# A five-engine kernel of four conditionings and four mixture layers: new order of calls, 128-row bias products, 38 half-size fillers

## The edit

The bias operand and the ones it is multiplied with get 128 rows (the added rows hold zeros). A filler is 256 columns wide in place of 512, and there are 38 in place of 30. The lists of calls of all five engines are written anew; of TensorE's, the first part and a stretch of the middle are shown, of the others only the list of loads. Waits of `base` for a free bank are passed to it, and `up_scaled`, which may now stand ahead of `gate_scaled`, has a wait of its own for the gated product.

```diff
-        ones = sb("ones", [BIASK, H], fp32r)
+        ones = sb("ones", [P, P], fp32r)
...
-        bias_in = {MLPS[m]: sb(f"bias_in{MLPS[m]}", [BIASK, TILES * P], fp32r) for m in TURNED}
+        bias_in = {MLPS[m]: sb(f"bias_in{MLPS[m]}", [P, TILES * P], fp32r) for m in TURNED}
...
+            load_piece(0)
+            load_networks(0)
             load_group(0)
-            load_networks(0)
-            load_piece(0)
+            load_networks(1)
+            load_kernels(0)
+            load_map()
             load_group(1)
-            load_networks(1)
+            load_context()
+            load_group(2)
+            load_piece(1)
             load_x(0)
-            load_piece(1)
-            load_group(2)
-            load_kernels(0)
             load_piece(2)
+            load_piece(3)
             load_group(3)
-            load_context()
-            load_piece(3)
+            load_piece(4)
+            load_x(1)
             load_group(4)
-            load_x(1)
-            load_piece(4)
+            load_first_bias()
+            load_kernels(1)
+            load_piece(5)
+            load_piece(6)
             load_group(5)
-            load_piece(5)
-            load_first_bias()
-            load_map()
             load_group(6)
-            load_piece(6)
-            load_kernels(1)
+            load_x(2)
+            load_piece(7)
             load_group(7)
-            load_piece(7)
-            load_x(2)
+            load_piece(8)
             load_group(8)
-            load_piece(8)
             load_group(9)
-            load_piece(9)
             load_group(10)
             load_x(3)
+            load_piece(9)
+            load_group(11)
             load_piece(10)
-            load_group(11)
+            load_group(12)
+            load_group(13)
+            load_rows()
+            load_group(14)
             load_piece(11)
-            load_group(12)
-            load_rows()
-            load_group(13)
             load_piece(12)
-            load_group(14)
             load_piece(13)
+            load_piece(14)
+            load_piece(15)
             scales_to_dram()
-            load_piece(14)
             scales_to_rows()
-            load_piece(15)
...
             def mixed_bias_high(i):
                 act.wait_ge(mb_ok, i + 1)
-                s.activation(bias_in[MLPS[TURNED[i]]][:, :], bias_terms, ACT.Copy).then_inc(mb_hi_ok, 1)
+                act.wait_ge(zero_ok, 3 + i)
+                s.activation(bias_in[MLPS[TURNED[i]]][0:BIASK, :], bias_terms, ACT.Copy).then_inc(mb_hi_ok, 1)
...
+                for m in TURNED:
+                    v.memset(bias_in[MLPS[m]][:, :].bitcast(fp32), 0.0).then_inc(zero_ok, 1)
...
             def up_scaled(c, t):
+                if c >= 2:
+                    after(dve, h_ok, t, NCH, c - 1)
+                else:
+                    after(dve, h_ok, t - 1, NCH, c + 3)
                 after(dve, u_mm, t, NCH, c + 1)
                 v.tensor_tensor(gu[:, c % 2, 1, :], bank["U"][:, 0:ICH],
...
                 for _ in range(n):
-                    mm(bank["X2"][:, :].rearrange("p (a n) -> p a n", n=P), ident_b[:, :],
-                       ident_b[:, None, :].broadcast_to((P, H // P, P)), start=True, stop=True)
+                    mm(bank["X2"][:, 0:2 * P].rearrange("p (a n) -> p a n", n=P), ident_b[:, :],
+                       ident_b[:, None, :].broadcast_to((P, 2, P)), start=True, stop=True)
...
-                mm(condbank[l][:, :].rearrange("p (k n) -> p k n", k=KH), ones[:, 0:P],
-                   bias_in[l][:, t * P:(t + 1) * P][:, None, :].broadcast_to((BIASK, KH, P)), start=True, stop=False)
+                mm(condbank[l][:, :].rearrange("p (k n) -> p k n", k=KH), ones[:, :],
+                   bias_in[l][:, t * P:(t + 1) * P][:, None, :].broadcast_to((P, KH, P)), start=True, stop=False)
...
-            def base(l, t, k):
+            def base(l, t, k, free=None):
 
                 if k == 0:
                     if t == 0:
                         pe.wait_ge(w_lo_ok, base_pieces[l])
                     after(pe, c_lo_ok[l], t)
-
-                    if l < 3:
-                        after(pe, x_ok[l], t - 1)
-                    elif t < 2:
-                        after(pe, x_ok[t], TILES - 1)
-                    else:
-                        after(pe, x_ok[3], t - 2)
-                    if l < 2 and t == 0:
-                        pe.wait_ge(bd_ok, l + 1)
+                    freed(free)
...
-            warm_up(6)
+            warm_up(8)
             networks_first(0, free=None)
+            warm_up(2)
             networks_second(0, free=(net_act[0], 0, 1))
+            warm_up(2)
             attention_logits(0, free=(net_act[0], 0, 2))
+            warm_up(2)
+            networks_first(1, free=(att_dve[0], 0, 1))
+            turn_attention(0, free=None)
+            warm_up(4)
+            context(free=None)
+            repeat_attention(0, free=(att_dve[0], 0, 6))
             turn_weights(0, 0)
-            warm_up(3)
-            networks_first(1, free=(att_dve[0], 0, 1))
-            warm_up(2)
             networks_second(1, free=(net_act[1], 0, 2))
-            warm_up(3)
+            warm_up(4)
             attention_logits(1, free=(net_act[1], 0, 4))
-            warm_up(7)
+            mix_first(0, free=None)
+            warm_up(16)
+            cond_turned(0, 0, free=(att_dve[1], 0, 1))
             turn_weights(0, 1)
-            turn_attention(0, free=None)
-            warm_up(2)
             turn_weights(1, 0)
-            repeat_attention(0, free=(att_dve[0], 0, 6))
-            warm_up(2)
-            mix_first(0)
-            warm_up(4)
             turn_attention(1, free=(diag0_ok, 0, 2))
+            repeat_attention(1, free=(att_dve[1], 0, 8))
+            mix_first(1, free=(ctx_ok, 0))
             turn_weights(1, 1)
-            context()
-            warm_up(1)
-            cond_turned(0, 0, free=(att_dve[1], 0, 1))
             turn_weights(2, 0)
-            turn_weights(2, 1)
-            repeat_attention(1, free=(att_dve[1], 0, 8))
-            mix_first(1)
-            turn_weights(3, 0)
             hidden_logits(0, 0, free=(rep_ok, 0, 2))
-            base(0, 0, 0)
-            turn_weights(3, 1)
+            base(0, 0, 0, free=(bd_ok, 0, 1))
             base(0, 0, 1)
             cond_turned(0, 1, free=(c_lo_ok[0], 0))
             turn_hidden(0, 0, free=(rt[0], 0, RT, 2))
...
+            base(1, 0, 3)
             turn_weights(10, 0)
-            base(1, 0, 2)
+            turn_hidden(1, 0, free=(rt[1], 0, RT, 2))
             turn_weights(10, 1)
-            turn_convolved(1, free=(c_lo_ok[1], 0))
-            base(1, 0, 3)
             base(0, 2, 3)
+            experts(0, 2)
             turn_weights(11, 0)
-            experts(0, 2)
-            turn_hidden(1, 0, free=(rt[1], 0, RT, 2))
+            cond_turned(0, 3, free=(c_lo_ok[1], 1))
             turn_weights(11, 1)
-            cond_turned(0, 3, free=(c_lo_ok[1], 1))
+            turn_weights(11, 2)
+            turn_weights(12, 0)
+            experts(1, 0)
             turn_x(2, free=(cz_ok, 1))
             hidden_logits(1, 1, free=(hwt_lo_ok[1], 0))
-            turn_weights(11, 2)
-            experts(1, 0)
-            turn_weights(12, 0)
+            turn_weights(12, 1)
+            turn_weights(12, 2)
+            base(0, 3, 0, free=(x_ok[0], 2))
             turn_phases(2, free=(xt_ok, 2))
-            turn_weights(12, 1)
-            base(0, 3, 0)
-            turn_weights(12, 2)
+            hidden_logits(0, 3, free=(rt[1], 1, RT, 2))
+            base(1, 1, 0, free=(x_ok[1], 0))
+            base(1, 1, 1)
...
```

More of the change, by code:

```diff
@@ L756, in _ @@
             networks_first_out(0)
+            split_high(0)
+            networks_second_out(0)
+            warm_exp()
+            attention_exps(0)
             scale_weights(0)
[L758 to L760 removed]
             networks_first_out(1)
+            mixed_bias_high(0)
+            networks_second_out(1)
             scale_weights(1)
[L763 to L764 removed]
             split_high(1)
[L766 removed]
@@ L767, in _ @@
-            keep_weights(0, 1)
-            scale_weights(2)
             attention_exps(1)
             split_high(2)
-            mixed_bias_high(0)
+            context_out()
+            input_high(0, 0)
+            split_high(3)
+            scale_weights(2)
+            keep_weights(0, 0)
+            keep_weights(0, 1)
             keep_weights(1, 0)
             keep_weights(1, 1)
-            context_out()
-            split_high(3)
-            input_high(0, 0)
+            logits_low(0, 0)
@@ L777, in _ @@
+            exps(0, 0)
+            split_high(4)
+            keep_weights(2, 0)
             scale_weights(3)
-            keep_weights(2, 0)
-            split_high(4)
+            hidden_high(0, 0)
+            input_high(0, 1)
+            scale_weights(4)
             keep_weights(2, 1)
-            logits_low(0, 0)
             keep_weights(3, 0)
```

(123 more changed lines are left out.)

314 lines of the change are left out of this document (152 added, 162 removed).

## The computation

```python
def C0_C2_C3(x, emb, W0, b0, W1, b1, W2, b2, weight, bias_k):
    h = gelu(gelu(emb @ W0 + b0) @ W1 + b1)
    att = softmax(h @ W2 + b2)                       # 8 shares a sample
    agg_w = einsum('bk,koi->boi', att, weight)       # a 32x32 matrix a sample
    return einsum('boi,bih->boh', agg_w, x) + (att @ bias_k)[:, :, None]

def C1(x, c, weight, c_weight, bias):                # 9 taps, 4 groups
    return conv(x, weight, padding=4, groups=4) + (c @ c_weight.T)[:, :, None] + bias

def F0_F1_F3(x):                                     # 8 experts of rank 16
    w = gates(x @ W_router.T)                        # the two largest (0, 1) or all, mapped (3)
    return x @ W.T + b + einsum('bner,eor->bno', (x @ A) * w, B) * scaling

def F2(x):                                           # 8-bit values, inner width 1376
    q, s = quant(rmsnorm(x) * rmsnorm_weight)
    h = silu(q @ quant(Wg)) * (q @ quant(Wu))        # with their scales
    return quant(h) @ quant(Wd)

for C, F in stages:
    x = x + F(C(x))
```

## Where the time went without the edit

| | before |
|---|---|
| times of the executions | 169.14, 169.4, 174.24 us |
| span of the slowest core in the profiled execution (core 3) | 168.1 us |
| spans of the eight cores | 161.0 to 168.1 us |
| TensorE busy (matmuls) | 149.2 us, 89% |
| VectorE, ScalarE, GpSimd busy | 123.6, 103.4, 76.5 us |
| chain of waits: TensorE, VectorE, DMA, issue | 41%, 24%, 12%, 11% |
| read from device memory | 18.13 MB |

### Its profile

The page is one execution under the profiler, slowest core; times in us unless marked ns, Lnnn a source line. Parts: engine busy times, 40 slices in busy tenths (PEclk is TensorE's granted clock), DMA queues, the critical chain, the costliest instruction groups (busy, mean ns, idle before and its releaser), DMA issues.

```text
span 168.1 us, 2939 instructions; the slowest of 8 cores (161.0 to 168.1 us)
## 1 busy us (share of the span) xinstructions
PE 149.2 (89%) x892; PEld 102.1 (61%) x892; DVE 123.6 (74%) x389; ACT 103.4 (62%) x230; POOL 76.5 (46%) x85
## 2 busy tenths in 40 slices
PE   4369989889999998299899699999998999999992
PEld 1134458667788877277577377665675666667761
DVE  3353789999959973098988579989979887746561
ACT  3238378459688788177873656389385947771220
POOL 5150586924991700653871335164726457143300
PEclk9955799999999999879999999999999999999999
DMA  6899597998668796940479000000000000010031
GB/s 134 212 268 295 174 209 237 279 300 213 187 177 194 208 93 111 342 162 0 86 163 296 2 0 2 2 4 0 0 0 4 0 0 0 0 68 0 0 125 62
DMA packets 11672, 19.37 MB, mean 115 GB/s; under 512 B 1799, under 2 KB 4169, under 8 KB 11657
## 3 DMA queue, kind: packets, MB, share of 16 engines
q1 hardware_dynamic: 11657, 19.19, 42.5%
HBM read 18.13 MB, written 1.06 MB: 114 GB/s over the span
## 4 chain that ended last, share of the span: by engine, by line
PE 41%; DVE 24%; DMA 12%; issue 11%; ACT 4%; SPq 4%; POOL 3%; DVEq 0%; POOLq 0%; ACTq 0%
DMA wgu_s<-in_wd 5%; DMA gu<-in_b 4%; PE X L1466 4%; PE X L1713 3%; PE U L1681 3%; PE G L1681 3%; PE X L1568 3%; DVE wam L979 3%; DMA b2row<-in_b 2%; PE HB L1628 2%; PE YB L294 2%; DVE down_am L979 2%; PE YA L294 2%; PE YB L296 2%; DVE wscale L990 2%
## 5 line engine op out<-in xcount | busy, mean ns | idle before, releaser
L487 POOL TENSOR_TENSOR x<-x,bias 128x512 f32<-128x512 f32 x12 | 15.5, 1296 | 17.5 <-DMA router_b<-in_router_b 10.4
L500 POOL TENSOR_TENSOR late<-gu 128x344 f32<-128x344 f32 x16 | 14.7, 919 | 15.5 <-ACT gu L733 10.2
L451 POOL TENSOR_TENSOR w_both<-gu,w_both 128x648 fp32r<-128x648 f32 (+1 forms) x8 | 12.7, 1592 | 8.5 <-ACT w_both L627 8.5
L1466 PE MATMUL X<-ident_b 128*128 128x512 bf16 x30 | 12.3, 548 | 2.1 <-DVE ident_b L958 2.1
L1681 PE MATMUL G<-wgu,q_t 128*128 128x344 bf16 x64 | 12.0, 309 | 0.9 <-DVE gu L1216 0.8
L1681 PE MATMUL U<-wgu,q_t 128*128 128x344 bf16 x64 | 12.1, 311 | 0.0
L1216 DVE TENSOR_TENSOR gu<-G,wgu_s 128x344 f32<-128x344 f32 x16 | 8.2, 510 | 4.9 <-PE G L1681 2.5
L294 PE MATMUL YB<-w_both,c_hi 128*128 128x512 f32 x24 | 11.5, 481 | 0.0
L1713 PE MATMUL X<-wd,q_t 128*128 128x512 bf16 (+1 forms) x44 | 11.4, 380 | 0.0
L294 PE MATMUL YA<-w_both,c_hi 128*128 128x512 f32 x24 | 11.4, 474 | 0.0
L979 DVE TENSOR_REDUCE wam<-late 128x1 f32<-128x512 f32 x12 | 7.6, 678 | 4.2 <-DMA late<-in_wgu 4.2
(11 more groups left out here) (236 smaller groups left out, 437.0 us busy)
## 6 DMA issues: line engine op xcount, KB each, us to landing
late<-in_wgu SPq DMA_DIRECT2D x12, 256.0 KB, 4.1
gu<-in_w SPq DMA_DIRECT2D x6, 324.0 KB, 6.5
wgu_s<-in_wgu SPq DMA_DIRECT2D x7, 256.0 KB, 5.5
wgu_s<-scales SPq DMA_DIRECT2D x4, 344.0 KB, 7.6
x<-in_x SPq DMA_DIRECT2D x4, 256.0 KB, 6.1
late<-in_wd SPq DMA_DIRECT2D x4, 256.0 KB, 6.9
gu<-in_b SPq DMA_DIRECT2D x3, 256.0 KB, 5.4
bias<-in_bias SPq DMA_DIRECT2D x3, 256.0 KB, 8.4
```

The source lines that it names most:

```text
L451: g.tensor_tensor(lo, wslot[n % WSLOTS][:, 0:w], hi.bitcast(fp32), ALU.subtract).then_inc(w_lo_ok, 1)
L487: g.tensor_tensor(x[:, t, :], x[:, t, :], bias[l][:, :], ALU.add).then_inc(xb_ok[l], 1)
L500: g.tensor_tensor(hh[t % 2][:, c * ICH:(c + 1) * ICH], gu[:, c % 2, 1, :], gu[:, c % 2, 0, :], ALU.mult).then_inc(h_ok, 1)
L1466: mm(bank["X2"][:, :].rearrange("p (a n) -> p a n", n=P), ident_b[:, :], ident_b[:, None, :].broadcast_to((P, H // P, P)), start=True, sto ...
```

## A guess before measuring

TensorE was taken to bound the kernel from about 20 us on. From 169.4 us, 1.5 (start), 1.2 (bias products) and 1.2 (starving) gave 165.5; about half a microsecond of new waits made 166.0 us, range 162.5 to 170.8.

## On the chip

The edit saved 3.7% of the run time.

| | before | after |
|---|---|---|
| median of the executions | 171.5 us (4; 169.14 to 174.24) | 164.32 us (4; 162.86 to 164.49) |
| ratio after / before | | 0.963, 95% interval 0.9556 to 0.9705 |
| profiled execution: its time, slowest core's span | -, 168.1 us | 164.34, 162.6 us |
| spans of the eight cores | 161.0 to 168.1 us | 153.9 to 162.6 us |
| first conditioning product, slowest / quickest core | 24.02 / 23.34 us | 22.01 / 19.77 us |

The time fell by 3.7%. Disturbed executions are left out of the ratio, which is why it isn't the quotient of the two medians. From the page of after: total line, busy time by engine, chain.

What follows compares the result with a forecast made beforehand.

Steps and rivals of the forecast that it cites:

- Start: First conditioning product, directly behind sixteen half-size fillers, should start 2 to 3 us sooner; counted as 1.5 us gained.
- What the weight loads can't feed as fast is lost again, so I count 1.5 us: Behind the conditioning's start: of 2 to 3 us sooner only 1.5 us counted, the weight loads limiting the rest.
- Bias products: Eight bias products with 128 rows in place of 40: four late ones no longer break TensorE's stream; together 1.2 us.
- 0.1 to 0.25 us for each of eight: Gain counted for each bias product on TensorE when it gets 128 rows in place of 40; together 1.2 us.
- 3.4 us of idle time for the product's weight load: At the 40-row bias product: its weight load waits 3.4 us of issue in seven cases.
- Starving: TensorE's waits for weight group 11 (3.7 us) and gu (0.8 us): reordered loads should save 1.2 us of 4.5.
- I count 1.2 us: Gain from loading group 11 and the last weight pieces sooner, though group 11's last turn has less TensorE work before it.
- five waits over 0.6 us: TensorE on the slowest core of the kernel before, after 60 us: only five waits over 0.6 us.
- Small new waits: Place not named: about half a microsecond of the summed gain goes back in new small waits.
- The strongest way to the other side: Lighter fillers leave TensorE at half rate beyond 20 us, group 11's wait grows: 3 to 5 us more, 172.5; slower 0.14.

## Review

### Why the prediction held, and where it missed

The main cause of the shorter time is the new lists of calls, not the wider bias product nor the narrower fillers: these two put into the kernel before left it at 1.003 of its time (interval 0.998 to 1.007), while the new lists with the old 40-row product (and the half-size fillers) ran at 0.968 (0.952 to 0.984). Within the lists, the largest part shown is the earlier start. The first net's attention shares are taken at 11.3 us in place of 16.7: ScalarE has their exponentials ahead of the second net's work, and VectorE has the shares ahead of the reductions that wait for the loads of groups 1 and 2. So the bias operand is complete at 15.4 us in place of 23.2, and the first conditioning product starts at 19.8 to 22.0 us in place of 23.3 to 24.5. With nothing but 30 more fillers ahead of it, which gave the start back, the ratio rose from 0.963 to 0.986 (0.980 to 0.992): 2.3 of the 3.7 points, give or take 1.0 by both intervals (an estimate).

The traces divide the gain in the same way as the prediction's sum. On the slowest core the last matmul starts 5.5 us sooner (159.2 in place of 164.7): 2.0 us are the earlier first product, 1.9 a shorter stream behind it (the time to the last matmul less TensorE's waits), 1.6 fewer waits. On the quickest core it is 7.1 us: 3.6, 3.2 and 0.3. Forecast was a fall from 169.4 to 166.0 us, to 0.980; measured was 0.963.

- **Start, counted as 1.5 us.** The prediction saw that the attention's steps now stand ahead of the filler block and expected a start 2 to 3 us sooner. It was 2.0 us sooner on the slowest core and 3.6 on the quickest. The step that failed is "What the weight loads can't feed as fast is lost again, so I count 1.5 us": with the 30 fillers more, one core's first product came 2.8 us later and its last matmul 2.7 us later, so nothing was taken up on the way. By the ratios the term measured 3.9 us (2.3 to 5.6). The prediction also read only TensorE's list; what had held the product back were ScalarE's, with the exponentials 7 us behind their input, and VectorE's, with small operations behind a reduction that had waited 3.30 us for its load.
- **The same step holds only for lists made for it.** With the head of the lists turned round alone, the old kernel began at about 20 us and ended later than before: 1.021, and 1.014 when the worst wait was mended. Work that had stood ahead of the first product stood behind it, the next operands (the second net, the context, the split weights) were not there yet, TensorE waited and some products took 0.63 us in place of 0.40, at a granted clock of 0.86. So the lists are one cause that can't be cut in parts which add up.
- **Bias products, counted as 1.2 us.** "0.1 to 0.25 us for each of eight" was too small for TensorE's stream: it is 0.40 us for one product with its neighbours, and the stream of the quick cores was 3 us longer with 40 rows in the new lists (130.5 against 127.4 us), 2 us in the old ones. The kernel's time doesn't show it: putting the 40 rows back into the new lists gave 0.968 (0.952 to 0.984) against 0.963, and in the old lists the 128 rows gave nothing (0.999, 0.993 to 1.005), as other waits grew. The prediction also took 3.4 us of idle time for the product's weight load; 0.7 of them are one wait of the matmul itself, and the other 2.7 us, in six cases, are idle time of the weight load alone, in which the matmuls ahead still ran.
- **Starving, counted as 1.2 of 4.5 us.** The 0.8 us at the first gate products (those of layer 2) went, and so did the wait for weight group 11. In its place the slowest core waits 4.0 us for rows of biases that landed 10.3 us after their issue; the granted clock fell to 0.66 behind it, and products took steps of 0.43 us in place of 0.23. So the step "I count 1.2 us" is met by the 0.8 us and by nothing in the middle. What brought the waits from 60 us on from 6.9 to 4.9 us were also one of 0.8 us for ScalarE and one of 0.6 us for VectorE, which the prediction didn't count; it read five waits over 0.6 us there, and the trace has four. Moving the row loads ahead made the wait 7.4 us, for weights, and the kernel slower (0.973).
- **Small new waits, counted as 0.5 us.** Behind the first gate product there is one, of 0.7 us.
- **The strongest way to the other side** had TensorE at half rate beyond 20 us. On the slowest core sixteen fillers of 256 columns up to 22 us moved the next product by 3.27 us, 0.20 us each, where 512-column products later took steps of 0.23: half the rate. The product right behind them took 0.78 us, the ones from 23.6 us on had the fast rate, and the start was still the earlier one. With 512-column fillers in their place the ratio was 0.977, not below 0.963. Its time doesn't follow from its terms either: 166.0 and 3 to 5 us more are 169 to 171 us, not 172.5.

So the time was within the range and on the right side, but the fall was nearly twice the forecast: start and bias products were both sized too small, and what the waits gave came at other places than the middle. The errors lay on one side, and the range held, not the sum. What stays open: 1.4 of the 3.7 points are not told apart between the bias rows, the waits that went, and the late part of the lists. From the first gate product to the last matmul it is 67.1 us on every core in place of 71.2 to 73.3, less TensorE's waits 66.4 in place of 70.4 to 70.8. Of that the four bias products there are 1.3 us. The other 3 us are work moved ahead of the first gate product, as with 40 rows the whole stream is as long in the new lists as in the old (130.5 against 130.8 us); that work is also why a sooner start need not show at the first gate product, which the slowest core reaches at 92.0 us, before at 91.4 (argued, not tried). And no run had the new lists with a different filler count at an unchanged start, or with fewer fillers, though the operand of the first product stood ready 4.4 us ahead of it on the quickest core.

### What to carry to other kernels

On engines that take their calls in order, look for the short operation on the critical chain that stands behind one waiting for a load; the profile names the load, and TensorE pays for it later. An earlier start is worth its full length where the critical engine is busy behind it, but only if the other engines' lists bring the next operands as early, so move it through all lists or not at all. A change local to the stream shows in each core's stream (its time less its waits) and need not show in the kernel's time, which the slowest core sets, perhaps by a wait that the change doesn't touch: read all cores.

### What the runs showed of the hardware

- A product of 40 rows between products of 128 cost 0.40 us more than one of 128 rows with zeros in the added ones, with the same 512 columns: the step from the product ahead to it was 0.33 us in place of 0.23, the step from it to the next 0.42 in place of 0.23, and 0.11 us lay behind the eight products that followed. For eight of them TensorE's stream was 3 us longer in the new lists and 2 us in the old ones.
- The granted clock in the records was 1.00 from 10 to 20 us on the quickest core of before, while 512-column fillers took 2.88 us for seven, 0.41 each, against 0.24 each for the four of them from 20.72 us on. In the first 20 us the durations tell the rate and the record doesn't.
- Of four row loads of together 775 KB the last, of 7.5 KB, landed 10.3 us after its issue on the slowest core and 6.4 to 9.2 us on the others (DMA share 0.97 from 60 to 70 us on the slowest). With these loads put ahead, the piece of weights behind them in the list was what TensorE waited for.
- A wait of TensorE of 4.0 us was followed by ten microseconds with a granted clock of 0.66, in which 512-column products took steps of 0.43 us, against 0.23 later.
- The subtraction of 8 rows by 512 on VectorE took 1.55 us while GpSimd was at work on its own 648-column operation, and 0.68 us in the kernel after, where GpSimd was at work too, on a 512-column scaling. Whether GpSimd slows it was not tried.
